# Splitting the expert weights in the attention bodies, and reordering the expert blocks of a gated cross-attention layer

## The chip, the core and the metric

The kernel runs on one core of one Trainium2 chip. Its engines are TensorE (PE in the profile; PEld is its loading of stationary operands), VectorE (DVE), ScalarE (ACT), GpSimd (POOL) and SyncE (SP, which issues nearly all transfers). The metric is the device time of one execution in microseconds; lower is better. A granted clock of 1.0 is TensorE at 2.4 GHz, 0.5 is 1.2 GHz.

## The reference, cut to what matters

A layer has two halves: fp8-style attention over 8 rows of 256 tokens with a context of 1601 tokens each, and a feed-forward with one shared expert and the best of 8 routed ones per token:

```python
x = x + tanh(g_xattn) * attention(layernorm(x), ctx_2048)      # 8 rows, 8 head groups each
# feed-forward over T = 2048 tokens, H = 256, I = 512, E = 8
logits = x @ router_w.T                      # top 1 of 8
scores = sigmoid(where(is_top, logits, -inf))
xr = x[None] * scores.T[:, :, None]
gate, up = split(einsum('eth,ehf->etf', xr, gate_up_proj))
routed = einsum('etf,efh->eth', up * silu(gate), down_proj).sum(0)
shared = silu(x @ shared_gate_w) * (x @ shared_up_w) @ shared_down_w
x = x + tanh(g_ffn) * (shared + routed)
```

The weights of nine experts (the shared one and eight routed ones) are float32. Each float32 operand X of a product is used as two float16 halves, hi = X rounded and lo = X - hi, and a product is three matmuls (hi hi, lo hi, hi lo).

## The kernel before, in words

There are two blocks, one behind the other: each engine ends the first before it begins the second.

**Attention.** `plan` calls one body for each of 8 rows x 8 head groups (64 that attend, and one at the start that only prepares). A body has 15 steps, one for each tile of 128 keys. In a step, PE computes scores two tiles ahead (L604 to L606), ACT takes their exponential one tile ahead, into p_f and p_hi (L733, L734), DVE or POOL subtracts them into p_lo (L953 for even tiles, L1093 for odd ones), and PE multiplies by the values (L625 to L627). Between these stand jobs that prepare the next body, in the order of `STEP_JOBS`: projections (SP, KV), statistics and normalisation on DVE (L163 and after), transposes (ST, KT), maxima (MX, L884). The order on each engine is that of the code. In seven bodies (`phase_a`, head group 6 of a row that has a successor) the tokens and the context of the next row are prepared too.

**Experts.** A list `STEPS` holds 12 + 23 + 4 steps: three groups of 512 tokens by the shared expert, in four columns each (steps 0 to 11); 23 blocks of 128 routed tokens (steps 12 to 34); and the last group of the shared expert (steps 35 to 38). In iteration s PE does `gate_up(s + 2)` (12 matmuls of 512 columns: L1455 shared, L1466 block) and a `down` (12 matmuls of 256 columns: L1493, L1505). A block's hidden values are made with tokens as rows (L1590 silu on ACT, L1685 on DVE) and must be turned by PE (`turn_hidden`, L1475) before their halves are made (L1600 ACT, L1689 DVE); its input is turned by `turn_block` (L1436) and split (L1583 ACT, L1678 DVE). In an iteration of a block, PE has this order: `turn_hidden(s)`, `down(s - 1)`, `load_expert`, `gate_up(s + 2)`, `turn_block`. `gate_up(s + 2)` waits for `b_split`, because the turned product stands in the bank of gu that it will write.

The 27 parts of the expert weights (3 for each expert, 512 KB each) are loaded into a ring of four buffers (`e_stage`, L1382). ACT makes the hi halves (L1575), three in each of the shared steps from 1 on, and POOL (L1802) and DVE (L1647) the lo halves. Both engines do their steps of the shared expert in the same queue. The tokens are routed meanwhile (L1723 to L1756 on DVE), POOL scatters them to DRAM (L1839, 16 transfers behind its part of step 6), and SP loads a block when all 16 have landed. Behind the last block POOL gathers the results (L1845).

## Time and profile before

| | |
|---|---|
| median of 3 runs | 3852.6 us (3852.51 to 3854.77) |
| profiled execution, its own time | 3849.6 us |
| its span, first to last instruction | 3847.5 us |
| granted clock, mean | 0.927 |
| PE, DVE, ACT, POOL busy | 77%, 77%, 55%, 34% |
| first load of the experts (L1385) issued | at 3491.47 us of the span |

The busy shares are means over both blocks. The expert block, 9% of the span, has other limits than the attention, so the rows below are taken stage by stage.

### The profile page before, as it was taken

Reading aid. Unit: us, or ns where it says so; the run is one execution under the profiler, and the core shown is the slowest. Engines: PE = TensorE matmul, PEld = TensorE weight load, DVE = VectorE, ACT = ScalarE, POOL = GpSimd, SP = SyncE. Lnnn points to the kernel's source line nnn. Section 1 sums busy time; section 2 is a strip of 40 time slices with the busy share of each in tenths; the row PEclk is TensorE's granted clock in tenths of the full one; section 3 lists DMA queues with packets and bytes.
Section 4 is the critical chain, followed back from the end, with each engine's and each line's share of the span. In section 5 each row is a group of like instructions: output and inputs, shape, how many; then the busy total and the mean of one; then the engine's idle time right before and its main releaser. Section 6 shows DMA issues by size and latency. Waiting matters only on the chain. (4 is left out here: it accounts for less than half of the span.)

```text
span 3847.5 us, 82472 instructions
## 1 busy us (share of the span) xinstructions
PE 2980.7 (77%) x27075; PEld 2192.5 (57%) x27075; DVE 2955.7 (77%) x8517; ACT 2126.6 (55%) x4659; POOL 1293.5 (34%) x1400
## 2 busy tenths in 40 slices
PE   0588877788878887887888787888788788885476
PEld 0366656565656665665656565666566566663243
DVE  6688887888788887888788878888788878774322
ACT  0356655565556665666556565665566556662222
POOL 2233343334233332334333333333233433332502
PEclk9899999999999999998999898998999899997799
DMA  5000000000000000000000000000000000002312
GB/s 188 26 7 7 3 15 24 7 6 15 24 4 7 4 21 21 7 3 15 24 7 6 12 24 8 7 3 21 19 7 6 15 12 7 7 7 96 105 35 66
DMA packets 44567, 86.57 MB, mean 22 GB/s; under 512 B 4624, under 2 KB 28560, under 8 KB 43408
## 3 DMA queue, kind: packets, MB, share of 16 engines
q1 hardware_dynamic: 42640, 77.54, 6.0%
q8 instruction: 199, 3.26, 0.4%
q0 software_dynamic: 1536, 4.20, 0.3%
q14 instruction: 192, 1.57, 0.1%
HBM read 69.38 MB, written 12.34 MB: 21 GB/s over the span
## 5 line engine op out<-in xcount | busy, mean ns | idle before, releaser
L1093 POOL TENSOR_TENSOR p_lo<-p_f,p_hi 128x512 f16<-128x512 f32 x448 | 533.7, 1191 | 1671.8 <-ACT p_hi L734 1670.7
L625 PE MATMUL o_ps<-v_hi,p_hi 128*128 128x129 f16 (+1 forms) x3840 | 751.3, 230 | 4.2 <-DVE yo L966 3.8
L627 PE MATMUL o_ps<-v_hi,p_lo 128*128 128x129 f16 (+1 forms) x3840 | 749.0, 229 | 0.0
L626 PE MATMUL o_ps<-v_lo,p_hi 128*128 128x128 f16 (+1 forms) x3840 | 748.3, 228 | 0.0
L733 ACT ACTIVATE p_f<-score 128x512 f32<-128x512 f32 (+1 forms) x960 | 572.4, 596 | 222.9 <-PE score L606 206.5
L734 ACT ACTIVATE p_hi<-score 128x512 f16<-128x512 f32 (+1 forms) x960 | 578.0, 602 | 0.0
L884 DVE TENSOR_REDUCE mx<-work 128x1 f32<-128x802 f32 x512 | 488.6, 985 | 47.2 <-PE work L555 45.3
L535 PE MATMUL work<-wkv_hi,ctx_hi 128*128 128x256 f16 (+3 forms) x1664 | 456.7, 274 | 33.1 <-DVE v_lo L854 32.9
L535 PE MATMUL work<-wkv_lo,ctx_hi 128*128 128x256 f16 (+3 forms) x1664 | 454.8, 273 | 0.0
L535 PE MATMUL work<-wkv_hi,ctx_lo 128*128 128x256 f16 (+3 forms) x1664 | 454.6, 273 | 0.0
L625 PEld LDWEIGHTS o_ps<-v_hi,p_hi 128*128 128x128 f16 (+1 forms) x3840 | 396.0, 103 | 43.0 <-DVE yo L966 4.7
L626 PEld LDWEIGHTS o_ps<-v_lo,p_hi 128*128 128x128 f16 (+1 forms) x3840 | 395.2, 103 | 31.5 <-issue 1.4
L953 DVE TENSOR_TENSOR p_lo<-p_f,p_hi 128x512 f16<-128x512 f32 (+1 forms) x512 | 368.1, 719 | 48.2 <-ACT p_hi L734 40.2
L627 PEld LDWEIGHTS o_ps<-v_hi,p_lo 128*128 128x128 f16 (+1 forms) x3840 | 395.0, 103 | 0.0
L604 PE MATMUL score<-selfT_hi,kxT_hi 128*128 128x512 f16 (+1 forms) x832 | 334.2, 402 | 65.8 <-ACT p_hi L734 39.3
L683 ACT ACTIVATE raw_k<-work 128x256 f32<-128x256 f32 (+1 forms) x448 | 164.6, 367 | 310.1 <-PE work L535 310.1
L605 PE MATMUL score<-selfT_lo,kxT_hi 128*128 128x512 f16 (+1 forms) x832 | 331.8, 399 | 0.0
L606 PE MATMUL score<-selfT_hi,kxT_lo 128*128 128x512 f16 (+1 forms) x832 | 330.6, 397 | 0.0
L555 PE MATMUL work<-kxT_hi,selfT_hi 128*128 128x401 f16 x1024 | 243.8, 345 | 68.8 <-DVE mx L884 45.4
L692 ACT ACTIVATE raw_self<-bent,norm_bias,rstd 128x127 f32<-128x127 f32 x512 | 209.5, 479 | 140.6 <-DVE norm_bias L939 140.6
L1046 POOL TENSOR_TENSOR q_sum<-yo,q_mag 128x1024 f32<-128x1024 bf16 x64 | 160.1, 2501 | 306.9 <-DVE q_mag L780 306.9
L535 PEld LDWEIGHTS work<-wkv_hi,ctx_hi 128*128 128x128 f16 (+1 forms) x1664 | 164.9, 99 | 94.8 <-DVE v_lo L854 64.4
(259 smaller groups left out, 6665.8 us busy)
## 6 DMA issues: line engine op xcount, KB each, us to landing
smooth<-inv_smooth SPq DMA_DIRECT2D x64, 256.0 KB, 3.2
ctx_in<-in_ctxT SPq DMA_DIRECT2D x16, 800.5 KB, 4.3
e_stage<-in_w_gu SPq DMA_DIRECT2D x18, 512.0 KB, 4.9
w_stage<-in_w_self SPq DMA_DIRECT2D x8, 768.0 KB, 6.9
e_stage<-in_w_dn SPq DMA_DIRECT2D x9, 512.0 KB, 4.8
w_stage<-in_w_proj SPq DMA_DIRECT2D x4, 1024.0 KB, 7.2
x_slots<-v_lo SPq DMA_DIRECT2D x1, 2944.0 KB, 11.2
e_xb<-x_slots SPq DMA_DIRECT2D x23, 128.0 KB, 2.1
```

What stands on the lines that cost most here:

```text
L535: last = nc.tensor.matmul(o, (ctx_hi, ctx_hi, ctx_lo)[part][:, c, t * P:t * P + r], (wkv_hi, wkv_lo, wkv_hi)[part][:, c, bass.ds(self.wg * ...
L604: nc.tensor.matmul(o, k_hi, q_hi, start=True, stop=False)
L605: nc.tensor.matmul(o, k_hi, q_lo, start=False, stop=False)
L606: nc.tensor.matmul(o, k_lo, q_hi, start=False, stop=True).then_inc(scores_done, 1)
L625: nc.tensor.matmul(o, ph, v_hi[0:r, ap, k, :], start=first and j in (0, 3), stop=False, skip_group_check=True)
L626: nc.tensor.matmul(o[:, 0:D], ph, v_lo[0:r, ap, k, :], start=False, stop=False, skip_group_check=True)
L627: last = nc.tensor.matmul(o, pl, v_hi[0:r, ap, k, :], start=False, stop=final, skip_group_check=True)
L733: nc.scalar.activation(p_f[0:r, k % RING, :], s, ACT.Exp, scale=SCALE)
L734: nc.scalar.activation(p_hi[0:r, k % RING, :], s, ACT.Exp, scale=SCALE).then_inc(exp_done, 1)
L884: nc.vector.tensor_reduce(mx[:, j % 2, 4 + j // 2:5 + j // 2], spans, AX_XY, ALU.max).then_inc(free, 1)
L953: nc.vector.tensor_tensor(p_lo[0:r, k % RING, :], p_f[0:r, k % RING, :], p_hi[0:r, k % RING, :], ALU.subtract)\
L1093: nc.gpsimd.tensor_tensor(p_lo[0:r, m % RING, :], p_f[0:r, m % RING, :], p_hi[0:r, m % RING, :], ALU.subtract).then_inc(plo_pool, 1)
```

## The change

In each of the 64 attending bodies SP loads one 64th of all expert weights (`piece`, 128 rows of 432 float32), ACT makes its hi half at step 11, POOL its lo half at step 12, and SP stores both in DRAM (`w_split`) in the next body. The weights are laid out in advance so that one row of an expert's columns is contiguous. The expert block then loads finished halves: the first 8 pieces for the shared expert, and 56 pieces behind the tokens, in two transfers with rows of 864 bytes each. The ring, its waits and the splits in the shared steps are gone.

The turned product of a block now goes to the second half of acc (`hT`), a bank of its own, and all blocks' outputs to `acc[:, 0, :]`. PE's order in a block's iteration becomes `turn_hidden(s)`, `down(s - 1)`, `load_expert`, `turn_block`, `gate_up(s + 2)`. ACT and DVE make the silu and the product of step s + 1 ahead of the halves of step s, and ACT takes a block's output one iteration earlier, behind the other three.

```diff
+U = E + 1
+WU = CK * 2 * I + FC * H
+PIECES = B * G
+PIECE = U * WU // PIECES
+SHARED_PIECES = -(-WU // PIECE)
...
+        PIECE_HI_STEP, PIECE_LO_STEP = 11, 12
...
+                    if attend and k == PIECE_HI_STEP:
+                        self.act.wait_ge(piece_loaded, self.at * 16 + 16)
+                        if not (isinstance(self.at, int) and self.at == 0):
+                            self.act.wait_ge(piece_stored, self.at * 32)
+                        nc.scalar.activation(piece_hi[:], piece[:], ACT.Copy).then_inc(piece_hi_done, 1)
...
+                    if attend and k == PIECE_LO_STEP:
+                        pool.wait_ge(piece_hi_done, self.at + 1)
+                        nc.gpsimd.tensor_tensor(piece_lo[:], piece[:], piece_hi[:], ALU.subtract).then_inc(piece_lo_done, 1)
...
+            def store_piece(self, n):
+
+                self.sp.wait_ge(piece_lo_done, n + 1)
+                for i, x in enumerate((piece_hi, piece_lo)):
+                    self.sp.dma_start(w_split[bass.ds(n, 1), i].rearrange("a p n -> p (a n)"), x[:]).then_inc(piece_stored, 16)
+
+            def load_piece(self, n):
+
+                self.sp.dma_start(piece[:], a["w_experts"][bass.ds(n, 1)].rearrange("a p n -> p (a n)")).then_inc(piece_loaded, 16)
...
+                if attend:
+                    if not (isinstance(self.at, int) and self.at == 0):
+                        self.store_piece(self.at - 1)
+                    self.load_piece(self.at)
...
-        gu_hi = sb("gu_hi", [P, CK, U * 2 * I], F16)
-        gu_lo = sb("gu_lo", [P, CK, U * 2 * I], F16)
-        dn_hi = sb("dn_hi", [P, FC, U * H], F16)
-        dn_lo = sb("dn_lo", [P, FC, U * H], F16)
-        stage = sb("e_stage", [P, STAGE, WC], F32)
+        w_hi = sb("ew_hi", [P, U * WU], F16)
+        w_lo = sb("ew_lo", [P, U * WU], F16)
...
+        hT = acc[:].rearrange("p t h -> p (t h)")[:, TG // 2 * H:]
...
-                def load_part(n):
-                    u, i = n // WP, n % WP
-                    if n >= STAGE:
-                        wait_parts(sp, n - STAGE + 1)
-                    if i < CK:
-                        src = a["w_gu"][u, i * P:(i + 1) * P, :]
-                    else:
-                        src = a["w_dn"][u].rearrange("(c p) n -> p c n", p=P)
-                    sp.dma_start(staged(n), src).then_inc(w_loaded[n % STAGE], 16)
+                def load_pieces(n0, n1, done):
+                    for i, w in enumerate((w_hi, w_lo)):
+                        sp.dma_start(w[:].rearrange("p (n q) -> p n q", q=PIECE)[:, n0:n1, :], w_split[n0:n1, i].rearrange("n p q -> p n q"))\
+                            .then_inc(done, 16)
...
-                        for n in range(WP):
-                            load_part(n)
+                        load_pieces(0, SHARED_PIECES, shared_loaded)
...
-                for n in range(WP, PARTS):
-                    load_part(n)
+                load_pieces(SHARED_PIECES, PIECES, experts_loaded)
...
-                    if s >= 2 and STEPS[s - 2][0] == "shared":
+                    if s >= 2:
                         pe.wait_ge(h_made, s - 1)
-                    elif s >= 2:
-                        pe.wait_ge(b_split, STEPS[s - 2][1] + 1)
...
+                    n = STEPS[s][1]
                     pe.wait_ge(h_made, s + 1)
+                    if n == 0:
+                        pe.wait_ge(group_taken, SHARED_FIRST)
+                    else:
+                        pe.wait_ge(b_split, n)
                     for m in range(FC):
-                        last = nc.tensor.transpose(gu[:, s % 2, 0, m * P:(m + 1) * P], h_f[:, s % 2, m * P:(m + 1) * P], ident[:])
+                        last = nc.tensor.transpose(hT[:, m * P:(m + 1) * P], h_f[:, s % 2, m * P:(m + 1) * P], ident[:])
                     last.then_inc(hT_done, 1)
...
-                        if n < 2:
+                        if n == 0:
                             pe.wait_ge(group_taken, SHARED_FIRST)
                         else:
-                            pe.wait_ge(y_taken, n - 1)
+                            pe.wait_ge(y_taken, n)
                         e = self_expert[n]
...
-                                last = nc.tensor.matmul(acc[:, (n % 2) * 2, :], (h_hi, h_hi, h_lo)[i][:, s % 2, m * P:(m + 1) * P],
-                                                        (dn_hi, dn_lo, dn_hi)[i][:, m, bass.ds(e * H, H)],
+                                last = nc.tensor.matmul(acc[:, 0, :], (h_hi, h_hi, h_lo)[i][:, s % 2, m * P:(m + 1) * P],
+                                                        (w_hi, w_lo, w_hi)[i][:, bass.ds(e * WU + (CK * 2 * I + m * H), H)],
...
                             if STEPS[ahead][1] == 0:
                                 turn_block(0)
+                            if STEPS[ahead][1] + 1 < NB:
+                                turn_block(STEPS[ahead][1] + 1)
                         gate_up(ahead)
-                        if STEPS[ahead][0] == "block" and STEPS[ahead][1] + 1 < NB:
-                            turn_block(STEPS[ahead][1] + 1)
...
-                    gate_silu(s)
+                    if s == 0 or STEPS[s - 1][0] == "shared":
+                        gate_silu(s)
...
-                    for _ in range(3):
-                        if n < PARTS and s >= 1:
-                            split_hi(n)
-                            n += 1
...
-                    if s >= 2 and STEPS[s - 2][0] == "block":
-                        if s == 2 + SHARED_FIRST * FC:
-                            act.wait_ge(gate_done, 1)
-                        take_block(s - 2)
+                    if kind == "block" and s + 1 < NS:
+                        gate_silu(s + 1)
                     hidden_hi(s)
                     if ahead < NS and STEPS[ahead][0] == "block" and STEPS[ahead][1] == 0:
                         block_hi(0)
                     if ahead < NS and STEPS[ahead][0] == "block" and STEPS[ahead][1] + 1 < NB:
                         block_hi(STEPS[ahead][1] + 1)
+                    if s >= 1 and STEPS[s - 1][0] == "block":
+                        if s == 1 + SHARED_FIRST * FC:
+                            act.wait_ge(gate_done, 1)
+                        take_block(s - 1)
...
-                    hidden(s)
+                    if s == 0 or STEPS[s - 1][0] == "shared":
+                        hidden(s)
...
-                    if s >= 2 and parts:
-                        split_lo(parts.pop(0))
+                    if s >= 1 and STEPS[s - 1][0] == "shared" and STEPS[s - 1][2] == FC - 1:
+                        take_group(STEPS[s - 1][1], s - 1)
                     if STEPS[s][0] == "block":
+                        if s + 1 < NS:
+                            hidden(s + 1)
                         hidden_lo(s)
                     ahead = s + 2
...
-                parts = [n for n in range(PARTS) if n not in DVE_PARTS]
-                for _ in range(WP):
-                    split_lo(parts.pop(0))
                 for s in range(NS):
                     if STEPS[s][0] == "shared":
                         hidden_lo(s)
-                    for _ in range(2):
-                        if parts and s >= 1:
-                            split_lo(parts.pop(0))
                     if s == 6:
...
+    w_split = nc.dram_tensor("w_split", (PIECES, 2, P, PIECE), F16, kind="Internal").ap()
```

Three places in the order of the instructions (in the changed kernel the lines are numbered anew). PE, one block of the expert loop, before: gu is the output of gate and up, turn the turned input, acc the output of down.

```order
L1466 ISA [waits e_bT_done,e_b_split]
L1466 MATMUL gu<-gu_hi,e_bT_hi 128x512
...
L1466 MATMUL gu<-gu_hi,e_bT_lo 128x512
L1436 MATMUL turn<-e_ident,e_xb 128x128 [waits e_bT_done,e_xb1_loaded]
L1436 MATMUL turn<-e_ident,e_xb 128x128
L1475 MATMUL gu<-e_ident,e_h_f 128x128 [waits e_h_made]
L1475 MATMUL gu<-e_ident,e_h_f 128x128 x3
```

The same engine and place, now:

```order
L1505 MATMUL acc<-ew_hi,e_h_lo 128x256
L1539 TENSOR_LOAD e_expert
L1539 ISA x2
L1434 MATMUL turn<-e_ident,e_xb 128x128 [waits e_bT_done,e_xb2_loaded]
L1434 MATMUL turn<-e_ident,e_xb 128x128
L1462 ISA [waits e_bT_done,e_h_made]
L1462 MATMUL gu<-ew_hi,e_bT_hi 128x512
...
L1462 MATMUL gu<-ew_hi,e_bT_lo 128x512
L1476 MATMUL acc<-e_ident,e_h_f 128x128 [waits e_b_split,e_h_made]
L1476 MATMUL acc<-e_ident,e_h_f 128x128 x3
```

The turn of the next input moved ahead of gate and up, which no longer wait for e_b_split; the turn of the hidden values, now into acc, waits for the split of the block before.

ACT, one block of the expert loop, before:

```order
L1590 ACTIVATE e_silu<-gu 128x512 [waits e_h_made,e_gu_done]
L1608 ACTIVATE e_yb<-acc,gate 128x256 [waits e_yb0_stored,e_down_done]
L1600 ACTIVATE e_h_hi<-gu 128x512 [waits e_hT_done,e_down_done]
L1583 ACTIVATE e_bT_hi<-turn 128x256 [waits e_b_turned]
L1590 ACTIVATE e_silu<-gu 128x512 [waits e_h_made,e_gu_done]
```

And now:

```order
L1585 ACTIVATE e_silu<-gu 128x512 [waits e_h_made,e_gu_done]
L1595 ACTIVATE e_h_hi<-acc 128x512 [waits e_hT_done,e_down_done]
L1578 ACTIVATE e_bT_hi<-turn 128x256 [waits e_b_turned]
L1603 ACTIVATE e_yb<-acc,gate 128x256 [waits e_yb1_stored,e_down_done]
L1585 ACTIVATE e_silu<-gu 128x512 [waits e_h_made,e_gu_done]
```

The output of a block (e_yb) is taken last, and the silu is that of the following step. ACT in an attention body, steps 10 to 13, in the changed kernel; the fourth row is new, all else stands as before:

```order
L722 ACTIVATE selfT_lo<-work 1x512 [waits work_ready]
L747 ACTIVATE p_f<-score 128x512 [waits p_free,scores_done]
L748 ACTIVATE p_hi<-score 128x512
L768 ACTIVATE piece_hi<-piece 128x432 [waits piece_loaded]
L747 ACTIVATE p_f<-score 128x512 [waits p_free,scores_done]
```

POOL's piece_lo stands in the same way behind the last p_lo of a body.

## Rows read from the trace of the kernel before

**Rows 1.** The page's first line.
```profile
span 3847.5 us, 82472 instructions
```

**Rows 2.** A stretch of the expert loop: us, each engine's busy us, PEclk, DMA share, GB/s.
```profile
3665.00:3805.00 140.00, 102.99 (x620) 63.04 (x621) 36.85 (x62) 37.91 (x82) 0.00 (x0) 0.99 0.11 36
```

**Rows 3.** Waits from 3488 to 3640: who, for whom, us in total, times, longest.
```profile
ACT gu_hi L1575 <- DMA e_stage<-in_w_gu: 70.4, 12, 18.1
PE acc L1493 <- POOL e_h_lo L1806: 58.8, 7, 21.5
```

**Rows 4.** Timeline, start of the experts: start us, us, instruction [idle before, releaser].
```profile
3497.61 4.20 POOL L1802 TENSOR_TENSOR gu_lo<-e_stage,gu_hi 128x1024 f16<-128x1024 f32 x2 [3.07 <-ACT gu_hi L1575]
3497.72 2.04 DVE L147 TENSOR_SCALAR e_rstd<-e_tmp 128x4 int32<-128x4 int32 x1
3509.07 0.17 DVE L147 TENSOR_SCALAR e_rstd<-e_tmp 128x4 int32<-128x4 int32 x1
```

**Rows 5.** Timeline, shared steps, routing, scatter, first and last block, gather.
```profile
3513.62 0.61 PE L1455 MATMUL gu<-e_xT_hi,gu_hi 128*128 128x512 f16 x1 [4.83 <-DVE e_xT_lo L1673]
3535.72 0.27 PE L1493 MATMUL acc<-dn_hi,e_h_hi 128*128 128x256 f16 x1
3539.45 0.38 PE L1455 MATMUL gu<-e_xT_hi,gu_hi 128*128 128x512 f16 x1
3577.17 0.31 PE L1526 MATMUL turn<-e_hot,e_before 128*128 128x128 bf16 x1
3583.24 0.17 DVE L1756 TENSOR_SCALAR e_expert<-e_expert_f 1x23 int32<-1x23 f32 x1
3607.82 1.18 POOL L1839 DMA_INDIRECT x_slots<-e_xn,e_slot  x1 [0.18 <-issue]
3628.56 1.17 POOL L1806 TENSOR_TENSOR e_h_lo<-e_h_f,e_h_hi 128x512 f16<-128x512 f32 x1
3647.74 0.39 PE L1466 MATMUL gu<-gu_hi,e_bT_hi 128*128 x1 [1.13 <-DVE e_bT_lo L1678]
3799.16 0.39 PE L1466 MATMUL gu<-gu_hi,e_bT_hi 128*128 x1 [0.25 <-DVE e_h_lo L1689]
3815.05 0.98 POOL L1845 DMA_INDIRECT e_xn<-y_slots,e_slot  x1 [4.05 <-DMA y_slots<-e_yb]
```

**Rows 6.** Timeline, PE, one block of the loop.
```profile
3702.83 0.39 PE L1466 MATMUL gu<-gu_hi,e_bT_hi 128*128 x1 [0.26 <-DVE e_h_lo L1689]
3705.43 0.38 PE L1436 MATMUL turn<-e_ident,e_xb 128*128 128x128 f32 x2
3707.49 0.66 PE L1475 MATMUL gu<-e_ident,e_h_f 128*128 128x128 f32 x4 [1.69 <-DVE e_h_f L1685]
3707.99 0.27 PE L1505 MATMUL acc<-dn_hi,e_h_hi 128*128 x1
3709.19 0.27 PE L1505 MATMUL acc<-dn_hi,e_h_lo 128*128 x1
3709.71 0.39 PE L1466 MATMUL gu<-gu_hi,e_bT_hi 128*128 x1 [0.25 <-DVE e_h_lo L1689]
```

**Rows 7.** Timeline, ACT, DVE and POOL in an attention body.
```profile
1827.30 0.57 ACT L734 ACTIVATE p_hi<-score 128x512 f16<-128x512 f32 x1
1829.04 0.60 ACT L733 ACTIVATE p_f<-score 128x512 f32<-128x512 f32 x1 [1.17 <-PE score L606]
1837.03 1.15 POOL L1093 TENSOR_TENSOR p_lo<-p_f,p_hi 128x512 f16<-128x512 f32 x1 [5.67 <-ACT p_hi L734]
1810.36 1.74 DVE L163 TENSOR_TENSOR st_a<-stats 128x5 f32<-128x5 f32 x1
```

**Rows 8.** A stretch of the same body, columns as in rows 2.
```profile
1808.00:1814.00 6.00, 4.39 (x28) 3.65 (x29) 5.38 (x24) 4.75 (x11) 2.90 (x8) 0.50 0.01 3
```

**Rows 9.** DMA issues: transfer, count, KB each, median us from issue to landing.
```profile
e_stage<-in_w_gu SPq DMA_DIRECT2D x18, 512.0 KB, 4.9
x_slots<-v_lo SPq DMA_DIRECT2D x1, 2944.0 KB, 11.2
```

More of the change, by code:

```diff
@@ L1223, with experts_block @@
 NS = len(STEPS)
-def experts_block(nc, a, x1, x_slots, y_slots, out):
+def experts_block(nc, a, x1, x_slots, y_slots, w_split, out):
     with ExitStack() as ctx:
@@ L1290, in experts_block @@
         turn = ctx.enter_context(nc.psum_tensor("turn", [P, CK, TOK], F32))
-        w_loaded = [sem(f"ew{i}_loaded") for i in range(STAGE)]
-        w_hi = sem("ew_hi")
-        w_lo_pool = sem("ew_lo_pool")
-        w_lo_dve = sem("ew_lo_dve")
+        hT = acc[:].rearrange("p t h -> p (t h)")[:, TG // 2 * H:]
+        shared_loaded = sem("shared_loaded")
+        experts_loaded = sem("experts_loaded")
         small_loaded = sem("e_small_loaded")
@@ L1336, in experts_block @@
         NORM_STEPS = 1 + MOMENT_STEPS + 1
-        DVE_PARTS = tuple(n for n in range(WP, PARTS) if n % 3 == 0)
-        def lo_before(n):
-            dve = sum(1 for m in DVE_PARTS if m < n)
-            return n - dve, dve
-        def staged(n):
-            s = stage[:, n % STAGE, :]
-            return s if n % WP < CK else s.rearrange("p (c n) -> p c n", c=FC)
-        def part(n):
-            u, i = n // WP, n % WP
-            if i < CK:
-                return tuple(w[:, i, u * (2 * I):(u + 1) * (2 * I)] for w in (gu_hi, gu_lo))
-            return tuple(w[:, :, u * H:(u + 1) * H] for w in (dn_hi, dn_lo))
         shared_before = [sum(1 for kind, _, _ in STEPS[:s] if kind == "shared") for s in range(NS + 1)]
@@ L1454, in gate_up @@
                                 o = half * I + c * P
-                                last = nc.tensor.matmul(gu[:, s % 2, half, :], (gu_hi, gu_lo, gu_hi)[p][:, k, o:o + P],
+                                last = nc.tensor.matmul(gu[:, s % 2, half, :], (w_hi, w_lo, w_hi)[p][:, k * 2 * I + o:k * 2 * I + o + P],
                                                         (xT_hi, xT_hi, xT_lo)[p][:, k, n * TOK:(n + 1) * TOK],
@@ L1571, in _ @@
             def _(act):
-                def split_hi(n):
-                    act.wait_ge(w_loaded[n % STAGE], 16 * (n // STAGE + 1))
-                    nc.scalar.activation(part(n)[0], staged(n), ACT.Copy).then_inc(w_hi, 1)
                 def turned_hi(r):
@@ L1599, in hidden_hi @@
                         act.wait_ge(hT_done, STEPS[s][1] + 1)
-                        nc.scalar.activation(h_hi[:, s % 2, :], gu[:, s % 2, 0, :], ACT.Copy).then_inc(h_hi_done, 1)
+                        nc.scalar.activation(h_hi[:, s % 2, :], hT, ACT.Copy).then_inc(h_hi_done, 1)
                 def take_block(s):
@@ L1607, in take_block @@
                         act.wait_ge(yb_stored[j % 2], 16 * (j // 2))
-                    nc.scalar.activation(yb[:, j % 2, :], acc[:, (j % 2) * 2, :], ACT.Copy, scale=gate[:, 1:2]).then_inc(y_taken, 1)
-                for n in range(WP):
-                    split_hi(n)
+                    nc.scalar.activation(yb[:, j % 2, :], acc[:, 0, :], ACT.Copy, scale=gate[:, 1:2]).then_inc(y_taken, 1)
                 act.wait_ge(small_loaded, 32)
@@ L1615, in _ @@
                 turned_hi(0)
-                n = WP
                 for s in range(NS):
@@ L1764, in _ @@
                 nc.vector.tensor_tensor(router_lo[:], router[:], router_hi[:], ALU.subtract).then_inc(router_done, 1)
-                parts = list(DVE_PARTS)
                 for s in range(NS):
@@ L1785, in _ @@
                     if ahead < NS and STEPS[ahead][0] == "block" and STEPS[ahead][1] == 0:
-                        assert not parts
                         block_lo(0)
@@ L1789, in _ @@
                         block_lo(STEPS[ahead][1] + 1)
-                    if s >= 1 and STEPS[s - 1][0] == "shared" and STEPS[s - 1][2] == FC - 1:
-                        take_group(STEPS[s - 1][1], s - 1)
                 for r in range(NG):
@@ L1797, in _ @@
             def _(pool):
-                def split_lo(n):
-                    pool.wait_ge(w_hi, n + 1)
-                    hi, lo = part(n)
-                    nc.gpsimd.tensor_tensor(lo, staged(n), hi, ALU.subtract).then_inc(w_lo_pool, 1)
                 def hidden_lo(s):
@@ L1854, in program @@
     y_slots = nc.dram_tensor("y_slots", (NB * P, H), F32, kind="Internal").ap()
-    attention_block(nc, a, x1, inv_smooth, x_slots)
-    experts_block(nc, a, x1, x_slots, y_slots, out)
+    w_split = nc.dram_tensor("w_split", (PIECES, 2, P, PIECE), F16, kind="Internal").ap()
+    attention_block(nc, a, x1, inv_smooth, x_slots, w_split)
+    experts_block(nc, a, x1, x_slots, y_slots, w_split, out)
 _IN_SCALES = ["L0_xattn_q_in_scale", "L0_xattn_k_in_scale", "L0_xattn_v_in_scale", "L0_xattn_qx_in_scale"]
```

50 lines of the change are left out of this document (22 added, 28 removed).

## The prediction, made before the changed kernel ran

> **What bounds the kernel now.** I read the span first [rows 1], then the chain of waits that ended last, which lies wholly in the expert block, then the table of stages, the list of waits of the expert block, and the timelines of its start, of one block of its loop and of one attention body. The expert block takes the last 356 us of 3847.5. In its shared steps ACT waits 70.4 us for weight parts, since a part is loaded only when a buffer of the ring has been split, and PE waits 58.8 us for the lo halves of its own hidden values, which stand on POOL behind those splits and behind the scatter [rows 3]. So these steps go by the ring of weights, with PE mostly idle. In the loop over blocks the period is 6.88 us (3709.71 - 3702.83) and PE has 4.66 us of work in it [rows 6]: gate and up 2.60 (3705.43 - 3702.83), the turn of the hidden values 0.50 (3707.99 - 3707.49), down 1.31 (eleven steps to 3709.19 and one more of 0.11), and the turn of an input, two transposes, so half of the 0.50, 0.25. The other 2.2 us are two waits in a row: from the end of gate and up over silu and product to the turn (PE idle 1.69), and from the turn over the two halves to the next gate and up. The attention is bound by PE and DVE by turns, and nothing of it is taken away.
>
> **The change, part by part.**
>
> Start of the experts. POOL splits the three shared parts there, and three instructions of the first normalisation on DVE, whose like takes 0.17 us elsewhere, take 2.04 each, ending with POOL's (one of the three stands in [rows 4]). Without the splits they are short: 3 x 1.87 = 5.6 us off, on the path, since PE's first gate and up follows the second normalisation. It then starts at 3508.0 instead of 3513.62 [rows 5]. Its weights are there: 0.88 MB of halves, where three parts of 0.5 MB landed each in some 5 us [rows 9].
>
> Shared steps. From 3513.62 to 3535.72 (the first four gate and up, with the normalisations between) little waits for a split, so I leave the 22.1 us: 3530.1. Then one down (1.31) and the logits (2.42, from 3537.03 to 3539.45): 3533.8. Three times gate and up and down, 3 x 3.91 = 11.7, with no load and no split between: 3545.5. From the ranks on PE to the list of experts on DVE 6.2 us (3577.17 to 3583.41): 3551.7. The product of step 6 on DVE and its halves on ACT and POOL, 2.5 us (POOL's 1.17 from the row at 3628.56, and two of some 0.65, an estimate from ACT's 0.57 to 0.60 for 512 columns [rows 7]): 3554.3, where POOL begins to scatter. That was at 3607.82: 53.5 earlier, 47.9 of it from the ring. The scatter keeps its 20.7 us (3607.82 to 3628.56), and PE waits in it as before.
>
> From the scatter to the first block: 39.9 us before (3647.74 - 3607.82). Behind the scatter stood more splits on POOL and waits of ACT for parts (the longest of all 18.1 us [rows 3]). Now PE does down 7 to 10, gate and up 10 and 11, two input turns and the wait for the split of the first: 20.7 + 1.17, then 4 x 1.31 + 2 x 2.60 + 0.5 + 1.2, and about 2.2 because the clock has fallen in the scatter's wait, 36.2. With what overlaps (down 10 stands behind the first block) I take 35.3: 4.6 off.
>
> Blocks. PE's waits in a block are filled. Silu and product of step s + 1 are made one iteration ahead of their use, beside down and the turns. The halves of the turned product took 1.56 us (from 3708.15, the end of the turn, to 3709.71 [rows 6]); they now have a whole period, until the next turn writes hT. ACT and DVE have 1.9 and 1.8 us of work in a block (37.91 and 36.85 of 140 us, times 6.88 [rows 2]), less than half of 4.66. By my count ACT takes a block's output about 2 us before the next down writes its place. So PE is never without work: 4.66 us. The table of stages gives clock 0.99 with PE idle 1.69 at a time [rows 2, 6], so denser work does not lower it. From block 0 to block 22 it was 151.4 us (3799.16 - 3647.74); now 22 x 4.66 = 102.5 and 1.0 for the last shared group's bank: 47.9 off. From there to the gather it was 15.9 [rows 5]; the same work without one wait is 15.3: 0.6 off. The gather and all behind it stay.
>
> In the loop PE loads the expert's number into a register (L1539) ahead of gate and up. The trace has no row for it. Between the end of down and gate and up lie 0.41 us (3709.30 to 3709.71), and the split accounts for them; so at most 0.41 a block was hidden there, and at least nothing. I take nothing, since the other instructions of this kind show no gap; the upper end is 22 x 0.41 = 9 us. The Trainium skill (DMA: Bandwidth & Descriptors, Latency and other measured facts) puts such a load at 0.6 us at least; by an estimate from that figure the loop would lose 13 us, if the sequencer can't run ahead.
>
> Weights of the experts. 56 pieces x 2 halves x 128 x 864 bytes = 12.4 MB in one stream behind the tokens. At the rate of the 2.9 MB transfer with rows of 1 KB (11.2 us, 263 GB/s [rows 9]) that is 47 us, at that of one part at a time (4.9 us for 512 KB) 118 us. From about 3500 it ends at 3547 or at 3618. It is wanted at 3589.6 (3554.3 + 35.3). I take the first, as a stream this long is like the one that is long; the second would cost 28 us.
>
> Attention. ACT's added copy of 432 columns is about 0.53 us (0.57 for 512 [rows 7]) and stands where ACT then waits 1.17 us for scores. So it is in 56 of 64 bodies; in seven (phase_a) the gap is nil there but ACT waits 6 us soon after for PE, and in the last body it is 0.24. POOL's subtraction of 432 columns is 1.15 x 432/512 = 0.97 us in a wait of 5.67 us [rows 7]. SP's three issues come early in a body, some 40 us ahead of use. Lower bound 0, upper bound 64 x (0.53 + 0.97) = 96 us if nothing hid them; I take 1 us, near the gap's row. That POOL holds back DVE is seen in this case: an instruction of 5 elements takes 1.74 us beside POOL's long one [rows 7]. The Trainium skill (SBUF — State Buffer, Who interferes with whom) says that a DVE instruction with two SBUF inputs and a GpSimd instruction that reads SBUF exclude one another for their full length. By this, and the row agrees, each of the 64 new subtractions can hold a p_lo of DVE; by the rule alone it would be up to 62 us. But in the time from 1831.4 to 1832.4 DVE reduces maxima out of PSUM, so I keep 1 us.
>
> Sum: -5.6 - 47.9 - 4.6 - 47.9 - 0.6 + 1 = -105.6 us. The profiled execution took 3849.6, so 3744.0. The median of the runs is 3.0 above it: 3747.0 us.
>
> **The rivals.**
>
> Held in the loop: the register load, or another hand-over that I have as hidden, ends last in each block. For it: PE has no slack left. Against: the 0.41 bound. Price 9 to 13 us: 3758.
>
> Late weights: block 0 waits for the stream, by the slower of the two rates. For it: rows of 864 bytes and the x loads ahead. Price 28 us: 3775.
>
> POOL's port in the attention: the new subtraction falls on DVE's p_lo. 64 x 0.97 at most, half of it likely, since the DVE row behind it begins within a microsecond: 31 us, 3778; all of it 3809.
>
> Slower than before: ACT's copy ahead of the exponential of step 12 lets PE run dry, and the clock falls a second time in each body. The trace has it once, behind a pause of PE of some 3 us: the clock is 0.50 for 6 us, which costs 3 us of work [rows 8]. Price 0.5 + 3.0 = 3.5 us a body, 224 us in all: 3747 + 224 = 3971. It turns the result from 105.6 / 3.5 = 31 bodies on. Against: the gap of 1.17 us is twice the copy.
>
> More than forecast: the first shared steps also shorten (the 22.1 us were left whole), and PE's clock stays up longer. Up to 10 us: 3737.
>
> **How the numbers follow.** Forecast as it stands 0.70, its own range 3738 to 3756; held in the loop 0.12; late weights 0.05; POOL's port 0.06; more than forecast 0.05; slower 0.02. The range 3735 to 3776 takes in the first three and the last gain and leaves out half of POOL's port and the slower case. A measurement of this kernel tells 0.2% (7.7 us) from no change. All cases but the last are beyond it: faster 0.97, same 0.01, slower 0.02.
>
> **What would show it.** Period of gate and up in the loop 4.66 us, with PE idle near 0 between its instructions. Scatter beginning about 63 us behind the first load of the experts (116 before). DVE's first normalisation without instructions of 2 us. No wait of PE for the expert weights at block 0. Attention bodies of 47.6 us as now and the same length of the whole attention within 2 us. The forecast is wrong if the first load of the experts comes over 5 us later than 3491.5, if the period is above 4.9, or if block 0 waits for a transfer.

## The result and the profile after

The changed kernel takes 3753.0 us (median of 4 runs, 3749.4 to 3757.6), the kernel before 3852.6 us (median of 4, 3847.2 to 3854.8). The ratio is 0.9744 with a 95% interval of 0.9727 to 0.9761: 99.5 us off by the medians, where 105.6 were forecast. The time lies 6 us above the forecast of 3747.0, inside the range 3735 to 3776 and inside the likeliest case's own range. The profiled execution took 3757.6 us, the slowest of the four and 13.6 above the 3744.0 that was forecast for it, so stages are compared within it and totals by the medians.

The first line of the page [rows 1]:

```profile
span 3755.8 us, 83200 instructions
```

The timeline at the same places as in [rows 4, 5] (start us, us, engine line operation, in brackets the idle time before it and its releaser): first load of the experts, first normalisation, wait of the second one, first gate and up, scatter, block 0, block 22, gather.

```profile
3508.74 0.38 SPq L1385 DMA_DIRECT2D e_x<-x  x1
3510.34 2.40 SPq L1389 DMA_DIRECT2D router<-in_router  x1
3515.05 0.17 DVE L152 TENSOR_SCALAR e_rstd<-e_tmp 128x4 int32<-128x4 int32 x1
3520.73 1.40 DVE L1646 BATCH_NORM_STATS2 e_stats<-e_x 128x6 f32<-128x256 f32 x4 [2.33 <-DMA e_x<-x]
3527.73 0.61 PE L1451 MATMUL gu<-e_xT_hi,ew_hi 128*128 128x512 f16 x1 [7.24 <-DVE e_xT_lo L1658]
3571.68 1.18 POOL L1811 DMA_INDIRECT x_slots<-e_xn,e_slot  x1 [0.17 <-issue]
3606.57 0.39 PE L1462 MATMUL gu<-ew_hi,e_bT_hi 128*128 x1 [0.92 <-DVE e_bT_lo L1663]
3708.14 0.38 PE L1462 MATMUL gu<-ew_hi,e_bT_hi 128*128 x1
3723.34 0.98 POOL L1817 DMA_INDIRECT e_xn<-y_slots,e_slot  x1 [4.10 <-DMA y_slots<-e_yb]
```

From these and the rows of before, with everything counted from the first load of the experts (3491.47 before, as the row below shows, 3508.74 after):

```profile
3491.47 0.37 SPq L1385 DMA_DIRECT2D e_x<-x  x1
```

| stage | before | after | difference | forecast |
|---|---|---|---|---|
| first load to first gate and up | 22.15 | 18.99 | -3.2 | -5.6 |
| to the scatter | 94.20 | 43.95 | -50.3 | -47.9 |
| to block 0 | 39.92 | 34.89 | -5.0 | -4.6 |
| to block 22 | 151.42 | 101.57 | -49.9 | -47.9 |
| to the gather | 15.89 | 15.20 | -0.7 | -0.6 |
| to the end of the span | 32.45 | 32.46 | 0.0 | 0 |
| all of the experts | 356.0 | 247.1 | -109.0 | -106.6 |
| first load itself (the attention) | 3491.5 | 3508.7 | +17.3 | +1 |

So the expert block did what was worked out for it, within 2.4 us in every stage, and the attention, which was to stay, became 17.3 us longer in this execution.

The loop, as in [rows 2] and [rows 6]: a stretch of it (columns as in rows 2), and PE in one block.

```profile
3640.00:3700.00 60.00, 60.00 (x396) 39.88 (x395) 22.69 (x41) 24.63 (x54) 0.00 (x0) 1.00 0.19 58
```

```profile
3658.25 0.38 PE L1462 MATMUL gu<-ew_hi,e_bT_hi 128*128 x1
...
3660.84 0.60 PE L1476 MATMUL acc<-e_ident,e_h_f 128*128 128x128 f32 x4
...
3662.59 0.38 PE L1434 MATMUL turn<-e_ident,e_xb 128*128 128x128 f32 x2
3662.80 0.38 PE L1462 MATMUL gu<-ew_hi,e_bT_hi 128*128 x1
```

PE is busy for all of the 60 us, and no row of the block has an idle time: the waits of 1.69 and 0.25 us of [rows 6] are gone. The period is 4.55 us (3662.80 - 3658.25). Between block 0 and block 22 PE waits for another engine in one place only, ahead of the loop's steady part, until the bank of the last shared group is free:

```profile
3616.23 0.63 PE L1476 MATMUL acc<-e_ident,e_h_f 128*128 128x128 f32 x4 [1.47 <-DVE e_x L1684]
```

Of the waits of [rows 3], that of ACT for weight parts is gone; that of PE for POOL in the scatter is what is left (3505 to 3608: who, for whom, us in total, times, longest).

```profile
PE acc L1493 <- POOL e_h_lo L1784: 16.8, 1, 16.8
```

The stream of expert weights, from the table of DMA issues (transfer, count, KB, us from issue to landing): issued at 3517.82, its second half landed some 42 us later, at 3560, 46 us ahead of block 0.

```profile
ew_lo<-w_split SPq DMA_DIRECT2D x1, 6048.0 KB, 42.4
```

**Where the attention grew.** The exponential of the last 65 context rows (ACT, p_f 65x512) comes once in a body, so the distance between two of them is the length of a body. Here are four in a row, of before and of after; between the first and the second the loop jumps back.

```profile
1044.69 0.59 ACT L733 ACTIVATE p_f<-score 65x512 f32<-65x512 f32 x1 [0.59 <-PE score L606]
1103.84 0.59 ACT L733 ACTIVATE p_f<-score 65x512 f32<-65x512 f32 x1 [0.58 <-PE score L606]
1155.58 0.59 ACT L733 ACTIVATE p_f<-score 65x512 f32<-65x512 f32 x1 [0.59 <-PE score L606]
1203.15 0.59 ACT L733 ACTIVATE p_f<-score 65x512 f32<-65x512 f32 x1 [0.58 <-PE score L606]
```

```profile
1050.04 0.59 ACT L747 ACTIVATE p_f<-score 65x512 f32<-65x512 f32 x1 [0.59 <-PE score L620]
1112.84 0.59 ACT L747 ACTIVATE p_f<-score 65x512 f32<-65x512 f32 x1 [0.58 <-PE score L620]
1163.93 0.59 ACT L747 ACTIVATE p_f<-score 65x512 f32<-65x512 f32 x1 [0.59 <-PE score L620]
1211.51 0.59 ACT L747 ACTIVATE p_f<-score 65x512 f32<-65x512 f32 x1 [0.58 <-PE score L620]
```

The last distance is 47.6 us in both: an ordinary body costs nothing more, and the 21 ordinary bodies sum to 999.7 us before and after. The first two distances are 110.9 us before and 113.9 after. Over all 64 bodies the 17.2 us more (from the first of these exponentials to the last) lie in six pairs of bodies at the loop's jump (12.0), in the seven bodies that also prepare a row's context (4.5) and in the last body (1.5), the rest being -0.8. Only the first of these holds up in other executions with this attention code (e1, e6 and e11 below): there the six pairs take 13.4, 13.4 and 8.8 us more than before. The last body's 1.5 us came in this execution alone: in the other three it is 0.2 to 0.3 us longer than before. The seven bodies sum to 452.6 us before and 457.1 after, to 454.3, 451.2 and 454.8 in the other three, and to 456.4 in e3, which makes no subtraction.

What stands at the jump, before: PE's timeline, then a stretch of it.

```profile
1053.41 0.39 PE L604 MATMUL score<-selfT_hi,kxT_hi 128*128 128x512 f16 x1 [3.27 <-issue]
```

```profile
1050.00:1056.00 6.00, 2.73 (x16) 1.61 (x14) 1.36 (x6) 1.08 (x2) 1.16 (x1) 0.81 0.18 56
1056.00:1062.00 6.00, 5.98 (x59) 4.94 (x58) 3.47 (x13) 3.38 (x7) 0.17 (x1) 0.91 0.01 3
```

And after, on PE and on SP's queue, and the same two stretches:

```profile
1058.26 0.39 PE L618 MATMUL score<-selfT_hi,kxT_hi 128*128 128x512 f16 x1 [2.78 <-issue]
1062.96 0.26 PE L538 MATMUL work<-w_self,xq_hi 128*128 128x128 f16 x1 [1.93 <-issue]
1056.95 0.35 SPq L1187 DMA_DIRECT2D smooth<-inv_smooth  x1
1057.48 0.35 SPq L1157 DMA_DIRECT2D w_split<-piece_hi  x1
1058.02 0.35 SPq L1157 DMA_DIRECT2D w_split<-piece_lo  x1
1058.55 0.35 SPq L1161 DMA_DIRECT2D piece<-in_w_experts  x1
```

```profile
1056.00:1062.00 6.00, 2.76 (x17) 1.94 (x18) 0.92 (x4) 1.08 (x2) 1.15 (x1) 0.78 0.39 122
1062.00:1068.00 6.00, 5.04 (x38) 3.85 (x38) 2.67 (x11) 2.72 (x6) 0.00 (x0) 0.65 0.02 5
```

In both kernels PE pauses some 3 us at each jump and waits for nothing that the profile names (a seventh such pause, in the last row, made no body longer). In the changed kernel the three transfers of a piece (432 KB) start at that pause, the two stores within it and the load 0.3 us behind its end, the DMA traffic of the 6 us goes from 56 to 122 GB/s, and 4.7 us later PE comes out of a second pause of 1.93 us; the clock of the next stretch is 0.65 instead of 0.91.

The other suspect is POOL's subtraction beside DVE. In an ordinary body it takes 1.00 us beside DVE's reduction out of PSUM, as forecast. In the body at the jump shown above, as in most of the six, it takes 1.45 beside a DVE instruction with two SBUF inputs. In four of the seven bodies that prepare a context it takes 2.58, beside DVE's subtraction of the context halves. In the last body it is DVE that is held: its p_lo takes 1.49 us where the same instruction took 0.69 in the kernel before (at 3467.37).

```profile
1212.12 1.00 POOL L1132 TENSOR_TENSOR piece_lo<-piece,piece_hi 128x432 f16<-128x432 f32 x1
1113.45 1.45 POOL L1132 TENSOR_TENSOR piece_lo<-piece,piece_hi 128x432 f16<-128x432 f32 x1
1113.30 0.74 DVE L825 TENSOR_TENSOR xt<-xt,lnw_bc 128x512 f32<-128x512 f32 x1
519.38 2.58 POOL L1132 TENSOR_TENSOR piece_lo<-piece,piece_hi 128x432 f16<-128x432 f32 x1
519.23 1.87 DVE L1005 TENSOR_TENSOR ctx_lo<-ctx_in,ctx_hi 128x1601 f16<-128x1601 f32 x1
3485.04 1.00 POOL L1132 TENSOR_TENSOR piece_lo<-piece,piece_hi 128x432 f16<-128x432 f32 x1
3485.11 1.49 DVE L972 TENSOR_TENSOR p_lo<-p_f,p_hi 65x512 f16<-65x512 f32 x1 [1.96 <-ACT p_hi L748]
```

These rows show that the two engines hold one another, not what it costs. The held p_lo of the last body starts behind the last exponential, so the 1.5 us above are not its doing, and it is at most 0.8 us longer. In the kernels with one subtraction a body the 2.58 us come in just those context bodies that take 65.4 us or more, where the others take 64 to 65; but bodies of 66.0 us also come without it, once before and three times in e3.

### The profile page after: what moved, and what is told of

Its sections match the earlier page's. It is cut to its first block and busy times, and to the rows that moved or that the text cites. A ratio compares the mean times of both kernels' runs of the same rounds, so it can differ in the third digit from the quotient of the medians.

```text
span 3755.8 us, 83200 instructions
## 1 busy us (share of the span) xinstructions
PE 2982.4 (79%) x27075; PEld 2203.7 (59%) x27075; DVE 2933.3 (78%) x8509; ACT 2131.0 (57%) x4696; POOL 1314.2 (35%) x1445
## 3 DMA queue, kind: packets, MB, share of 16 engines
q8 instruction: 199, 3.26, 0.4%
```

## The experiments

Twelve kernels, each with runs of the kernel before on the same chip. "Against before" is the ratio with its 95% interval. "Experts begin" is the first load of the experts in the profiled run (before: 3491.5).

| kernel | median us | before us | against before | experts begin |
|---|---|---|---|---|
| e1 pieces only | 3864.9 | 3849.2 | 1.0037 (1.0025 to 1.0049) | 3505.6 |
| e2 engines' part only | 3855.2 | 3849.2 | 1.0014 (1.0004 to 1.0024) | 3499.6 |
| e3 transfers only | 3860.9 | 3849.2 | 1.0025 (1.0015 to 1.0034) | 3503.2 |
| e4 changed, transfers late | 3744.2 | 3849.2 | 0.9728 (0.9714 to 0.9742) | 3496.4 |
| e5 transfers only, late | 3849.7 | 3850.8 | 0.9999 (0.9989 to 1.0010) | 3492.0 |
| e6 changed, old loop | 3802.6 | 3850.8 | 0.9873 (0.9855 to 0.9890) | 3505.5 |
| e7 = e4 + lo on DVE | 3738.7 | 3850.8 | 0.9703 (0.9686 to 0.9721) | 3501.8 |
| e8 = e7 + new start | 3736.9 | 3850.8 | 0.9702 (0.9687 to 0.9717) | 3491.5 |
| e9 three subtractions | 3878.5 | 3852.3 | 1.0074 (1.0061 to 1.0088) | 3520.5 |
| e10 three copies | 3858.9 | 3852.3 | 1.0018 (1.0006 to 1.0030) | 3500.2 |
| e11 changed again | 3752.9 | 3852.3 | 0.9748 (0.9735 to 0.9762) | 3504.3 |
| e12 = e8 again | 3732.5 | 3852.3 | 0.9695 (0.9677 to 0.9712) | 3499.6 |

**e1, is it the attention?** The attention of the changed kernel with the expert block of the kernel before.

```diff
-    experts_block(nc, a, x1, x_slots, y_slots, w_split, out)
+    experts_block(nc, a, x1, x_slots, y_slots, out)
```

> The kernel before, with the whole work on pieces added to the attention bodies (load, hi copy on ACT, lo subtraction on POOL, two stores), and the expert block as before: nobody reads the split pieces. By the prediction's term for the attention: +1 us, 3853.6. If the 17 us by which the profiled attention of the changed kernel is longer belong to this work: +13 to +17, 3866 to 3870, with the first load of the experts at 3505 to 3509 instead of 3491.5.

Measured: ratio 1.0037, so 14 us (10 to 19) longer, with the experts beginning 14.1 us later and taking 358.5 us (356.0 before). The pieces cost this by themselves; the term of +1 us is wrong.

**e2 and e3, engines or transfers?** e2 keeps the copy and the subtraction:

```diff
-                    if not (isinstance(self.at, int) and self.at == 0):
-                        self.store_piece(self.at - 1)
-                    self.load_piece(self.at)
+                    if isinstance(self.at, int) and self.at == 0:
+                        self.load_piece(self.at)
```

> As e1, but one piece is loaded in the first body and nothing more is transferred: ACT's copy and POOL's subtraction in all 64 bodies stay. Engine theory (POOL's subtraction and DVE's exclude one another, or ACT's copy delays the exponential): the attention is as long as in e1, +13 to +17 us. Transfer theory: within 3 us of the kernel before.

e3 keeps the load and the stores, which carry zeros:

```diff
-                        nc.scalar.activation(piece_hi[:], piece[:], ACT.Copy).then_inc(piece_hi_done, 1)
...
-                        nc.gpsimd.tensor_tensor(piece_lo[:], piece[:], piece_hi[:], ALU.subtract).then_inc(piece_lo_done, 1)
```

> As e1, but with the transfers alone: the load of 216 KB and the two stores of 108 KB at the start of each of the 64 bodies, no copy and no subtraction (the stores carry zeros; nobody reads them). Transfer theory (the three transfers at a body's start hold up the instruction fetch at a loop's jump or the row's own loads): +10 to +17 us, and a second pause of PE named issue, of 1 to 2 us, behind the one of 3 us in bodies 16, 24 and 32. Engine theory: within 3 us of the kernel before.

Measured: e2 0.14% (2 to 9 us), e3 0.25% (6 to 13 us). Both theories hold in part: 5.4 and 9.6 us by the ratios, and their sum of 15.0 agrees with e1's 14. e3's second pauses of PE came behind three of the six jumps (1.18, 1.49 and 0.83 us), not behind the 24th body.

**e4 and e5, the bytes or their place?** Both wait for the exponential of step 4 ahead of the transfers; e4 is the changed kernel, e5 is e3. The wait stands in all 64 bodies, and in the first body of a row it also delays a load of residuals behind it.

```diff
                 if attend:
+                    sp.wait_ge(exp_done, self.at * NT + (PIECE_DMA_STEP + 1 + EXP_CREDIT))
                     if not (isinstance(self.at, int) and self.at == 0):
                         self.store_piece(self.at - 1)
```

> The changed kernel, with the load and the stores of a piece issued behind the exponential of step 4 instead of at a body's start. Transfer theory: the second pause of PE behind the loop's jump goes and the attention is 4 to 12 us shorter than in the changed kernel, total 3741 to 3749. Engine theory: same as the changed kernel, 3753 within 3 us.

> As e3 (the kernel before with the pieces' transfers alone), but each body issues them behind its exponential of step 4 instead of at its start. If the place of the transfers is what costs (they meet the fetch of instructions behind the loop's jump): within 3 us of the kernel before, and no pause of PE named issue over 0.9 us but the one of 3 us at each jump. If the bytes as such cost: +9 to +12 us as in e3.

Measured: e5 is at the kernel before (0.9999), where e3 was at 1.0025 with the same bytes. So the cost of the transfers lies in their place: the intervals of e3 and e5 don't meet, and e5's allows 4 us at most. The ordinary bodies take 47.6 us in both, so it is the place in the bodies at the jumps that counts. e4 is 6 to 9 us below the changed kernel (by the ratios 0.9744 and 0.9728, and by the medians), as expected, but the intervals of the ratios overlap, so by itself it shows no gain. Neither e4 nor e5 has a second pause of PE of 0.8 us or more behind a jump. At the same jump as above, SP issues the smooth load at 1055.28 and the pieces' transfers 17 us later (0.5 us in the changed kernel), and the 6 us in which PE takes up its work again show 52 GB/s:

```profile
1072.48 0.36 SPq L1157 DMA_DIRECT2D w_split<-piece_hi  x1
```

```profile
1054.00:1060.00 6.00, 3.14 (x14) 1.93 (x15) 1.21 (x6) 1.08 (x2) 1.15 (x1) 0.56 0.16 52
1060.00:1066.00 6.00, 5.96 (x58) 4.84 (x56) 3.69 (x13) 3.29 (x7) 0.38 (x1) 0.87 0.01 3
```

The nineteen bodies next to the jumps (the two of each of the six pairs, the body ahead of each pair, and the body at that place in the last row) sum up as follows, in the profiled runs: 1043.7 and 1045.4 us (before, e5: no transfer at the jump, no subtraction); 1052.3 (e3); 1043.6 to 1051.5 (e2, e4, e7, e8, e10, e12: a subtraction, no transfer there); 1055.2 to 1059.1 (after, e1, e6, e11: both). By these sums most of the changed kernel's extra lies next to the jumps. The sums of kernels without a transfer at the jump spread over 8 us, up to 0.8 below e3's, so the sum of one execution doesn't separate the two causes; that rests on the ratios of e3 and e5.

**e6, what the loop gives.** The changed kernel with the blocks' order and banks of before (two of its edits):

```diff
-                        last = nc.tensor.transpose(hT[:, m * P:(m + 1) * P], h_f[:, s % 2, m * P:(m + 1) * P], ident[:])
+                        last = nc.tensor.transpose(gu[:, s % 2, 0, m * P:(m + 1) * P], h_f[:, s % 2, m * P:(m + 1) * P], ident[:])
...
-                            if STEPS[ahead][1] + 1 < NB:
-                                turn_block(STEPS[ahead][1] + 1)
                         gate_up(ahead)
+                        if STEPS[ahead][0] == "block" and STEPS[ahead][1] + 1 < NB:
+                            turn_block(STEPS[ahead][1] + 1)
```

> The changed kernel with split weights read from DRAM, but the blocks' order of work and the bank of the turned product as before. By the prediction's sum the loop gives 47.9 and 0.6 us of the whole: 3753 + 48.5 = 3801, with a period of 6.88 us. Rival: weights in one layout and no splits already shorten the loop, period under 6.5 and 3790 or less.

Measured: 3802.6, 48 to 50 us above the changed kernel (by the ratios and by the medians); block 0 to block 22 took 151.5 us against 101.6, and the waits of [rows 6] are back:

```profile
3703.55 0.66 PE L1473 MATMUL gu<-e_ident,e_h_f 128*128 128x128 f32 x4 [1.69 <-DVE e_h_f L1663]
3705.76 0.39 PE L1464 MATMUL gu<-ew_hi,e_bT_hi 128*128 x1 [0.25 <-DVE e_h_lo L1667]
```

The rival (a shorter loop by the new weights alone) is out.

**e9 and e10, which of the two instructions?** e2 with two more subtractions, or two more copies, into a spare tile:

```diff
+                        for i in range(2):
+                            nc.gpsimd.tensor_tensor(spare[:, i, :], piece[:], piece_hi[:], ALU.subtract)
```

```diff
+                        for i in range(2):
+                            nc.scalar.activation(spare[:, i, :], piece[:], ACT.Copy)
```

> As e2 (no transfers, one copy and one subtraction per body), but POOL makes the subtraction of 432 columns three times in each body, two of them into a spare tile. If e2's 5 us come from POOL's subtraction (it holds DVE or POOL's own p_lo late): 10 to 16 us over the kernel before, 3861 to 3867. If they come from ACT's copy, or are chance: as e2, +3 to +8.

> As e2, but ACT makes the copy of 432 columns three times in each body, 1.65 us instead of 0.55, where it waits 1.17 us for scores. If e2's 5 us come from ACT's copy: 3861 or more, since the gap of 1.17 us is then overrun by 0.5 us in 56 bodies; the prediction's hidden-in-the-gap theory gives at most 0.5 us a body, +28 us, and nothing if PE has slack behind it.

Measured: three copies cost what one does (0.18% against 0.14%, within the intervals), so a copy costs nothing that shows, though three of them overrun the gap of 1.17 us; the ordinary bodies stay at 47.6 us, so there was slack behind it. Three subtractions cost 0.74%, 28 us, above the 10 to 16 expected and more than three times 5.4. So e2's 5 us are put down to the subtraction. Rows of an ordinary body of e9 show a part of it:

```profile
1211.87 1.97 POOL L1134 TENSOR_TENSOR spare<-piece,piece_hi 128x432 f16<-128x432 f32 x2
1213.79 1.45 POOL L1135 TENSOR_TENSOR piece_lo<-piece,piece_hi 128x432 f16<-128x432 f32 x1
1213.41 0.97 DVE L973 TENSOR_TENSOR p_lo<-p_f,p_hi 65x512 f16<-65x512 f32 x1
```

The later subtractions reach DVE's p_lo, which takes 0.97 us instead of 0.68, and the body goes from 47.6 to 47.9 us, which makes some 18 of the 28 us over 64 bodies. The one subtraction of the changed kernel ends at 1213.12 in such a body (1212.12 + 1.00), and DVE's p_lo starts at 1213.66: in the 21 ordinary bodies it stays clear by half a microsecond, while in those whose DVE work differs it meets an instruction of DVE, as the rows of 1.45 and 2.58 us show.

**e7, e8, e11, e12, a faster version.** e7 moves the lo halves of shared steps 7 to 15 to DVE:

```diff
+                    if STEPS[s][0] == "shared" and s >= LO_ON_DVE:
+                        shared_lo(s)
                     if s >= 1 and STEPS[s - 1][0] == "shared" and STEPS[s - 1][2] == FC - 1:
```

> e4 (the changed kernel with late transfers, 3744.2), and the lo halves of shared steps 7 to 15 made by DVE instead of POOL, so that they no longer stand behind the scatter and the gather. By the waits of PE and DVE for POOL there (16.8 and 19.6 us): block 0 starts 8 us earlier, then bound by the scatter's end and the load behind it, and the tail behind the gather is 4 us shorter: 3732. Rival: the clock falls in the now longer pause of PE before block 0 and gives back 3 us or more: 3736 to 3740.

Against e4, block 0 came 7.9 us earlier behind the first load and the tail from the gather was 3.9 us shorter, as expected, but from block 0 to block 22 it took 104.3 us instead of 101.6. The rival named the clock, which would give back 3 us, and the stretches before and at block 0 (at 3590.8) show it: PE is done early, idles, and starts the blocks at half clock.

```profile
3579.80:3585.80 6.00, 0.00 (x0) 0.00 (x0) 0.00 (x0) 0.00 (x0) 4.38 (x5) 0.75 0.23 94
3585.80:3591.80 6.00, 2.16 (x7) 1.13 (x8) 1.54 (x3) 1.29 (x4) 0.00 (x0) 0.50 0.42 131
3591.80:3597.80 6.00, 6.00 (x25) 3.01 (x24) 0.69 (x1) 0.60 (x1) 0.00 (x0) 0.62 0.00 0
```

8.9 us of the experts' 246.0 are gone. By the ratios (0.9728 and 0.9703) the whole is 9.6 us shorter, with intervals that overlap by a little; the medians, 3744.2 and 3738.7, are of two chips. So the 3732 that was expected did not come, and the rival's 3736 to 3740 did. The profiled run began its experts 5.5 us later than e4's, in an attention that is the same code.

e8 changes the start of the experts as well:

```diff
-                    if r == 0:
+                    if r == 1:
                         load_pieces(0, SHARED_PIECES, shared_loaded)
...
                 norm(0)
-                norm(1)
                 turned_lo(0)
+                norm(1)
```

> e7, and at the start of the experts the second group of tokens is loaded ahead of the shared weights, DVE makes the lo half of the first turned group ahead of the second normalisation, and ACT takes the first group ahead of the router. First gate and up 14 us behind the first load instead of 19; PE is busy 38 of the 42 us from there to the scatter, so 3 to 5 us come through: 3728. Rival: DVE's chain of four normalisations bounds the routing and nothing comes through: 3732.

First gate and up came 14.1 us behind the first load instead of 18.7, and 2.5 us of that reached block 0 (86.4 against 88.9); the experts took 234.0 us against 237.1. By total times e8 can't be told from e7: 3736.9, where 3728 was expected.

> The changed kernel once more, beside e12 on the same chip: 3753 within 4 us; first load of the experts at 3503 to 3509.

> The kernel of e8 once more: 3737 within 5 us, so 12 to 20 us under the changed kernel on the same chip.

On one chip, 3732.5 (3726.9 to 3742.7) against the changed kernel's 3752.9 (3752.2 to 3756.0): 20 us faster, and the intervals of the ratios don't meet. Of this, 12 us are in the experts (246.2 against 234.5).

## Why the prediction came out as it did

**Start of the experts (-5.6; measured -3.2).** The three instructions of 2.04 us are at 0.17, as forecast, and that part of the step is right. Missed: the second normalisation then waits 2.33 us for its tokens, and this is the whole 2.4. They stand behind 1.77 MB of halves in the queue, hi and lo together; the prediction's 0.88 MB is one of the two. Before, 1.5 MB of parts stood ahead of them as well, but the slow first normalisation hid the wait. e8, which turns that order round, gains 4.5 us at that place (with DVE's order changed too).

**Shared steps and block 0 (-47.9, -4.6; measured -50.3, -5.0).** Right in mechanism. The scatter began 62.9 us behind the first load, with 63 forecast; that it agrees so well is luck in part, as the start took 2.4 us more than forecast and the shared steps 2.4 less. No engine waits for the expert weights at block 0; PE's idle time there is 0.92 us, for the halves of its input, and the weights had landed 46 us before.

**Loop (-47.9; measured -49.9).** Right in mechanism and within 2 us: in the steady part PE is never idle, the wait for the last shared group's bank is 1.47 us (1.0 forecast), and a period is 4.55 us, since even the turns run a little denser than summed from separate rows. e6 gives the same 50 us by taking the loop's edits back. The register load in each block shows no gap. By an estimate from the Trainium skill's figure (DMA: Bandwidth & Descriptors, Latency and other measured facts) the loop was to lose 13 us if the sequencer couldn't run ahead; PE's 60.00 busy us of 60 show no such loss here.

**Attention (+1; measured +17.3 in the profiled run, 14 by e1's ratio).** This is the step that failed, and it carries the whole miss: the sum of the others came out 2.4 us better than forecast. The prediction's own sign of being wrong came true here, since the first load of the experts was issued 17.3 us later than before, where 5 was the limit. That the median still lies within 6 us of the forecast is not to the credit of this step: its miss of 13 us by e1 is small beside the range of 41, and the other stages gave back 2.4. Two parts of the step were mis-sized. The transfers had been priced by when their data are wanted, "some 40 us ahead of use", and not by what goes on where they are issued: issued at a body's start they cost 10 us in all (e3), and nothing measurable further back in the body, 17 us later at the jump shown (e5). POOL's subtraction had been placed beside DVE's reduction from one ordinary body, which is right for ordinary bodies (999.7 us before and after) and was carried over to 64, though the bodies at the jump, those with a context and the last have other DVE work. With the copy it costs about 5 us (e2); that these are the subtraction's is inferred from e9 and e10, and in which bodies they arise is not shown. ACT's copy costs nothing that shows (e10), as forecast. The rival of POOL's port named a mechanism that is there, but at 31 us, six times the price, and it put it on p_lo, which is held in the last body alone; elsewhere POOL itself is held, by other instructions of DVE. The rule of the Trainium skill (SBUF — State Buffer, Who interferes with whom) speaks of just this pair of instructions. The trace agrees where they meet (1.45, 2.58 and 1.49 us in the rows above), and the 62 us that the prediction worked out from it did not come, since in most bodies they don't meet.

**The rivals.** Held in the loop and late weights did not come (no idle PE in the steady loop, weights 46 us early), nor did the slower one: three copies a body (e10) still left the ordinary bodies at 47.6 us. Of more than forecast a little came: the expert block gave 2.4 us more than its terms.

**What stays open.** How the transfers at a jump slow it. The pause named issue comes on PE and ACT together, and the page lists queues of the kind instruction (3.26 MB on one of them), so a guess is that instructions are being fetched and that the pieces' packets stand in their way; the trace doesn't place those packets in time, and no run tests it, nor one that moves the transfers in the bodies at the jumps alone. Against the transfers as the only cause of second pauses, and against pauses as the only path: second pauses of 0.8 to 1.4 us also came in e2, e7, e10 and e12, which have no transfer of a piece there, though not in e4, e5 and e8. Nor is it known why the attention of one and the same code begins the experts at 3496.4, 3501.8, 3491.5 and 3499.6 (e4, e7, e8, e12), a spread as large as the effects of e2 and e3; these two rest on the ratios of the runs.

## What to carry to other kernels

A transfer that is early enough for its user is not yet free: ask what else is running where it is issued, at a loop's jump above all, and try it further back in the body; 17 us behind the jump was enough here. When work is added to every body of a loop, read the rows at that step in each kind of body, the first, the last and the one behind the jump too, not in the ordinary one alone. The loop in which PE waited twice in a row for other engines gave its periods' idle time in full once each hand-over had a whole period, and that term could be summed from rows to 2 us in 50.

## What the runs showed of the hardware

- The same 432 KB a body cost 10 us over the kernel (ratio 1.0025) when they are issued at a body's start, where in six bodies PE and ACT pause some 3 us at the loop's jump, and nothing measurable further back in the body (ratio 0.9999).
- When POOL's subtraction of two SBUF operands (1.00 us) met a DVE instruction with two SBUF inputs, in the rows above the one that came later was held: POOL for up to 2.58 us, DVE's p_lo for 1.49 instead of 0.69.
- Issuing can itself be slow behind large transfers: the router's load held SP 2.40 us (0.53 in the kernel before), and the 6 MB load of the lo halves held it 19.7 us. That cost nothing, as SP's next load, that of the first block, waits for the scatter, which begins at 3571.68:

```profile
3517.82 19.69 SPq L1381 DMA_DIRECT2D ew_lo<-w_split  x1
```

- Work that PE finishes earlier ahead of a wait can be lost again to the clock: in e8 PE idles 10.07 us before block 0, the granted clock from 3575.5 to 3581.5 is 0.50, and the first gate and up then takes 4.9 us (3582.83 - 3577.91), where it took 2.6 in the changed kernel (3606.57 to 3609.17) at a clock of 1.00.

```profile
3576.09 1.18 PE L1439 MATMUL turn<-e_ident,e_xb 128*128 128x128 f32 x4 [10.07 <-DMA e_xb<-x_slots]
3577.91 0.60 PE L1467 MATMUL gu<-ew_hi,e_bT_hi 128*128 x1 [0.64 <-DVE e_bT_lo L1668]
...
3582.83 0.27 PE L1498 MATMUL acc<-ew_hi,e_h_hi 128*128 128x256 f16 x1
```
